# Expert weights loaded in two halves, two blocks of rows apart

**Trace summary.** The page is one execution under the profiler, slowest core; times in us unless marked ns, Lnnn a source line. Parts: engine busy times, 40 slices in busy tenths (PEclk is TensorE's granted clock), DMA queues, the critical chain, the costliest instruction groups (busy, mean ns, idle before and its releaser), DMA issues.

```text
span 1989.5 us, 53172 instructions
## 1 busy us (share of the span) xinstructions
PE 1698.6 (85%) x15276; PEld 1303.3 (66%) x15277; DVE 1430.7 (72%) x4591; ACT 1167.3 (59%) x3374; POOL 1015.9 (51%) x1504
## 2 busy tenths in 40 slices
PE   4958999970028886699999999999999999999996
PEld 3857888860017785566767777777777777677763
DVE  3877888867881112778888888888888888888872
ACT  3866888850003332346666667666676666666754
POOL 3312333330004433526667776667776677766564
PEclk9978999985559998599999999999999999999998
DMA  4200000000005453111101111011111011110000
GB/s 147 59 16 16 22 24 22 22 22 11 24 5 83 78 79 55 34 18 23 22 17 24 24 24 24 17 22 24 24 24 22 18 23 24 24 23 17 13 5 7
DMA packets 95940, 58.82 MB, mean 30 GB/s; under 512 B 16913, under 2 KB 88977, under 8 KB 95889
## 3 DMA queue, kind: packets, MB, share of 16 engines
q1 hardware_dynamic: 88080, 44.36, 7.7%
q0 software_dynamic: 6656, 13.64, 6.7%
q10 hardware_dynamic: 1152, 0.21, 0.1%
HBM read 44.28 MB, written 13.89 MB: 29 GB/s over the span
## 4 chain that ended last, share of the span: by engine, by line
PE 73%; DVE 10%; issue 4%; ACT 4%; POOL 4%; DMA 2%; DVEq 2%; POOLq 0%; ACTq 0%; SPq 0%
PE psP L1609 22%; PE psO L1451 11%; PE psS L1683 8%; PE psR L1443 7%; PE psS L1599 5%; PE psS L1435 4%; PE psS L1571 3%; ACT pT L1240 2%; DVE arena L939 2%; DMA rows_in<-h_rows,token 2%; PE psR L1581 2%; PE psO L1581 2%; PE psS L1631 2%; POOL arena L715 2%; PE psP L1504 1%
## 5 line engine op out<-in xcount | busy, mean ns | idle before, releaser
L1609 PE MATMUL psP<-w,xsT 128*128 128x384 f16 x3072 | 543.6, 327 | 2.3 <-DVE aoT L1219 1.1
L1609 PEld LDWEIGHTS psP<-w,xsT 128*128 128x128 f16 x3072 | 299.3, 98 | 187.8 <-issue 4.0
L715 POOL TENSOR_TENSOR arena<-arena 128x512 f32<-128x512 f32 x192 | 338.0, 1761 | 35.4 <-POOL arena L715 20.8
L1343 ACT ACTIVATE arena<-psS,rwz 128x128 f32<-128x128 f32 x1024 | 279.5, 400 | 61.6 <-POOL zsum L721 49.6
L1451 PE MATMUL psO<-vx,pT 128*64 128x18 f32 x4096 | 240.3, 214 | 1.5 <-ACT pT L1240 1.5
L1451 PEld LDWEIGHTS psO<-vx,pT 128*64 128x64 f32 x4096 | 227.5, 140 | 5.3 <-issue 1.2
L1240 ACT COPY pT<-psR 128x512 f32<-128x512 f32 x256 | 151.9, 593 | 126.8 <-PE psR L1443 126.4
L661 POOL DMA_INDIRECT rows_in<-h_rows,token x80 | 75.7, 947 | 240.6 <-DVE token L1056 144.4
L1443 PE MATMUL psR<-ident,es 128*128 128x128 f32 x1024 | 170.2, 290 | 14.4 <-ACT pT L1240 14.1
L779 DVE TENSOR_REDUCE mx<-psS 128x16 f32<-128x1024 f32 x128 | 156.7, 1224 | 34.6 <-issue 15.6
L1683 PE MATMUL psS<-wo,aoT 128*128 128x512 f16 x768 | 180.4, 385 | 0.9 <-DVE aoT L1219 0.9
(11 more groups left out here) (300 smaller groups left out, 3284.9 us busy)
## 6 DMA issues: line engine op xcount, KB each, us to landing
ctok<-in_ctx_dram SPq DMA_DIRECT2D x128, 64.0 KB, 1.8
vdup<-in_ctx_dram SPq DMA_DIRECT2D x128, 64.0 KB, 3.2
expert_rows<-rows_out SPq DMA_DIRECT2D x40, 128.0 KB
h_rows<-hres SPq DMA_DIRECT2D x32, 128.0 KB, 1.8
arena<-in_L_ffn_W_dram SPq DMA_DIRECT2D x16, 256.0 KB, 4.2
out_dram<-result SPq DMA_DIRECT2D x64, 64.0 KB, 2.5
fetched<-expert_rows,fetch_row POOLq DMA_INDIRECT x128, 3.5
rows_in<-h_rows,token POOLq DMA_INDIRECT x80, 4.1
```

The source lines that it names most:

```text
L715: pool.tensor_tensor(z[:, 0:4, :], z[:, 0:4, :], z[:, 4 * c:4 * c + 4, :], ALU.add).then_inc(z_half, 1)
L1343: w = act.activation(z[:, e, :], psS[:, c, (e % 4) * DM:(e % 4 + 1) * DM], ACT.Copy, scale=rwz[:, off % 2, e:e + 1])
L1609: w = pe.matmul(psP[:, 0:3 * DM], xsT[:, buffer, x_part, e, :], w16[:, w_part, e, :], start=(e == 0 and part == 0), stop=(e == E1 - 1 and ...
```

**Old kernel.**

- time, median of 3 runs: 1988.78 us
- time of the profiled execution: 1991.43 us
- its span: 1989.5 us
- TensorE busy (matmul): 1698.6 us, 85%
- VectorE, ScalarE, GpSimd busy: 1430.7, 1167.3, 1015.9 us
- granted TensorE clock, mean: 0.922
- gathers `rows_in<-h_rows,token`: 80, median 4.1 us from issue to landing
- weight transfers, 256 KB each: 16, median 4.2 us from issue to landing
- share of the chain that ended last: TensorE 73%, VectorE 10%, DMA 2%

**Task.**

```python
logits = x @ Wr + br
top_vals, top_idx = jax.lax.top_k(logits, 2)
w = jax.nn.softmax(top_vals, axis=-1)
kv, ki = jax.lax.top_k(key_mat, cap)              # cap = 1280 rows for each of 8 experts
xe = x[flat_tok[ki]]
h1 = jnp.einsum('ech,ehf->ecf', xe, W1) + b1[:, None, :]     # W1: 8 x 128 x 512
h1 = jax.nn.gelu(h1, approximate=False)
y = jnp.einsum('ecf,efh->ech', h1, W2) + b2[:, None, :]      # W2: 8 x 512 x 128
out = jnp.zeros_like(x).at[tok].add(y * gate)
```

**Patch.** A load of weights becomes two: part 0 brings the first half of the columns of `w1_sb`, two of the four pieces of `w2_sb` and both biases, part 1 the other halves. In the expert loop part 1 stands two blocks after part 0 in SyncE's program; ahead of the loop both parts of the first expert go out together. The semaphore of a load counts six transfers where it counted four, and the three engines that wait for it wait for all six.

```diff
-            def load_weights(k, j, done, ahead=0):
+            def load_weights(k, j, done, part, ahead=0):
 
                 one = bass.ds(k, 1)
+                cut = slice(part * F0 // 2, (part + 1) * F0 // 2)
+                fs = slice(part * FB // 2, (part + 1) * FB // 2)
                 after(sp, yrow_sb, done)
-                sp.dma_start(w1_sb[:, j, :], w1_d[ahead:][one, j].rearrange("o c f -> (o c) f")).then_inc(w_in[j], 16)
-                sp.dma_start(w2_sb[:, j, :, :], w2_d[ahead:][one, j].rearrange("o p f c -> (o p) f c")).then_inc(w_in[j], 16)
-                with nc.allow_non_contiguous_dma(reason="one bias per partition"):
-                    sp.dma_start(b1_sb[:, j, :], b1_d[ahead:][one, j].rearrange("o p f -> (o p) f")).then_inc(w_in[j], 16)
-                sp.dma_start(b2_sb[:, j, :], b2_d[ahead:][one, j].rearrange("o q c -> (o q) c").broadcast_to([P, DM])).then_inc(w_in[j], 16)
+                sp.dma_start(w1_sb[:, j, cut], w1_d[ahead:][one, j].rearrange("o c f -> (o c) f")[:, cut]).then_inc(w_in[j], 16)
+                sp.dma_start(w2_sb[:, j, fs, :], w2_d[ahead:][one, j].rearrange("o p f c -> (o p) f c")[:, fs]).then_inc(w_in[j], 16)
+                if part == 0:
+                    with nc.allow_non_contiguous_dma(reason="one bias per partition"):
+                        sp.dma_start(b1_sb[:, j, :], b1_d[ahead:][one, j].rearrange("o p f -> (o p) f")).then_inc(w_in[j], 16)
+                    sp.dma_start(b2_sb[:, j, :], b2_d[ahead:][one, j].rearrange("o q c -> (o q) c").broadcast_to([P, DM])).then_inc(w_in[j], 16)
 
             def two_experts(k, last):
                 for t in range(BLOCKS):
-                    if t == 1:
-                        load_weights(k, 1, k * BLOCKS)
-                    if t == XT + 2 and not last:
-                        load_weights(k, 0, k * BLOCKS + XT, ahead=1)
+                    if t in (1, 3):
+                        load_weights(k, 1, k * BLOCKS, t // 2)
+                    if t in (XT + 2, XT + 4) and not last:
+                        load_weights(k, 0, k * BLOCKS + XT, (t - XT) // 2 - 1, ahead=1)
                     if t >= 2:
                         store_rows(k, t - 2)
...
-            load_weights(0, 0, 0)
+            for part in range(2):
+                load_weights(0, 0, 0, part)
...
-                        dve.wait_ge(w_in[t // XT], k * 64 + 64 + C)
+                        dve.wait_ge(w_in[t // XT], k * 96 + 96 + C)
...
-                        act.wait_ge(w_in[j], k * 64 + 64 + C)
+                        act.wait_ge(w_in[j], k * 96 + 96 + C)
...
-                    pe.wait_ge(w_in[t // XT], k * 64 + 64 + C)
+                    pe.wait_ge(w_in[t // XT], k * 96 + 96 + C)
```

**Forecast.** TensorE was taken to pace the expert stage, sometimes waiting for gathers. Savings of 2.3, 1.1, 0.3 and 1.6 us, some 5 us, less about 1 us taken back, gave about 4 us off 1988.8: 1984.8 us, range 1979.5 to 1990.5.

**After the run.** About level: a run takes 0.46% less time than it did.

The kernel takes 1979.22 us, the median of 12 runs, against 1988.82 us for the kernel before in 12 runs beside it. The ratio is 0.9954, with a 95% interval of 0.9945 to 0.9963: about 9.1 us less (7 to 11). The profiled execution took 1979.65 us, with a span of 1977.8 us. All ratios here are of fast executions; the only slow one, of the kernel that cuts a load by partitions, took 6559.61 us, where its five others took 1979.04 to 1980.42.

What follows compares the result with a forecast made beforehand.

Steps and rivals of the forecast that it cites:

- SyncE's added issues: On SyncE, two DMA issues added per load of weights; said to be off the chain, with no cost counted.
- about 1 us was set down: Mid-run, second halves meet other gathers, which have 1.5 us of slack; about 1 us of the saving taken back.
- the 5.6 us that a mid-iteration gather was said to have held: Expert loop, mid-iteration: a block has about 5.6 us before TensorE feels a late gather.
- fewer bytes per burst, the rest two blocks later: Weight loads beside gathers: large pieces of each burst halved, second half about two blocks later; halved excess saves gather time.
- the waits behind an iteration's start: Just behind an iteration's start: gather asked for late, even the bare 4 us shows, so these waits stay.
- the gather of 6.37 us: Gather on the chain, issued as an expert's weights do; halving its excess over the median saves 1.1 us.
- the late gather in mid-iteration: Gather of 8.76 us beside a weight load; with its excess halved, lands in about 6.4 us and saves 2.3 us.
- the total of 24.7 us of waits: Expert stage: TensorE's seven waits for a gather, 18.6 + 6.1 us, the only place the change can matter.
- the slow products behind a wait: TensorE, one slow group of products behind a late gather, 3.31 us against 1.73; could go too, 1.6 us.

**Why the prediction had the direction and half the size.**

**The main cause.** TensorE waits for gathers that land late beside a load of weights, and they land sooner when the load is not issued as two 256 KB transfers half a microsecond apart. With w1 alone cut into two partition halves, back to back, everything else as before, the kernel took 1978.47 us against 1988.7 (ratio 0.9947, 0.9933 to 0.9961). That is the change's gain (0.9954) within the intervals. The distance of two blocks isn't needed: with both halves of each load issued together it took 1980.36 us against 1989.1. The gain lies in the expert stage: in one trace of each kernel, from its first gather to the end of its last product, it took 186.1 us before and 188.3 with w2 issued ahead of w1, but 174.7 to 178.3 us in the eight kernels that cut w1.

**Right: the place and the direction.** The prediction said that the change can matter only where TensorE waits for a gather in the expert stage, and forecast 1984.8 us, 4 us less. The time fell by about 9 us, to 1979.22 us, 0.3 us under the range's low end of 1979.5; by the ratio (0.9954 of 1988.8) it is 1979.6, just inside. No run shows a cost of SyncE's added issues. Second halves brought back 0.97 and 0.35 us of new waits, where about 1 us was set down; the gathers behind these took 6.65 and 6.03 us, so the 5.6 us that a mid-iteration gather was said to have held.

**Wrong: what of the change acts.** The prediction gave the gain to fewer bytes per burst, the rest two blocks later. With both halves issued together the gain stayed, so the direction came out right although one of the two reasons given for it was not needed. Nor does the place of the load explain it: with the uncut load of an iteration's start moved two blocks later the kernel took 1985.71 us (ratio 0.9987, 0.9978 to 0.9997), a small part of the gain, and new waits came in mid-iteration. Nor is it the length of the pieces in which rows move: w2 issued ahead of w1, with its shorter pieces (512 B and not 2 KB) at the head, took 1988.73 us (ratio 0.9999), and halves by partitions, with w1's pieces left at 2 KB, took 1979.66 us. The Trainium skill, DMA: Bandwidth & Descriptors, Queues, rings and completion order, says that a DMA engine takes turns between queues packet by packet; by that alone, w2 first might have helped, and the run shows no gain.

**Wrong: the waits behind an iteration's start were said to stay.** The prediction held that the gather is asked for late there and that the bare latency of about 4 us shows. They fell from 2.60, 2.73 and 5.16 us to 1.74, 1.67 and 3.88, by 3.2 us together; the waits in mid-iteration fell by 0.5 us on balance. Those gathers, too, met a load: they had landed in 3.81, 3.94 and 6.37 us and now do in 2.96, 2.88 and 5.09. Nor was 4 us bare latency: with the uncut load moved away from them, two of them landed in 2.46 and 2.44 us. Only the gather of 6.37 us had been counted, with 1.1 us, though it stands behind an iteration's start as well.

**Mis-sized: the late gather in mid-iteration.** It was to land in about 6.4 instead of 8.76 us and save 2.3 us. It landed in 7.26 us, and the wait fell from 3.17 to 1.67 us, by 1.5. And the total of 24.7 us of waits, from which the prediction started, held 8.16 + 2.65 us at the stage's head, which no load of the loop touches.

**Mis-sized: the slow products behind a wait.** One such group was counted, at 1.6 us. TensorE's busy time in the stage fell by 3.8 us (161.01 to 157.18 us for the same products). Eight products behind waits of 3.17 and 2.73 us had taken 3.47 and 3.16 us; behind 1.67 us each they took 1.94 and 1.89. During the products that took 3.47 and 3.16 us the granted clock was 0.54 and 0.58 of 2.4 GHz, mostly the lower of its two levels (1.2 GHz); after the shorter waits it was 1.00. The Trainium skill, TensorE: Matmul & The Clock Gate, Part 1, tells of a clock that is halved when the engine has been little busy; the trace agrees in kind, as the clock was low behind the waits of 3.17 and 2.73 us.

**What stays open.** Cutting w1 makes the first transfer smaller and also issues the load's bytes more slowly, as the same 512 KB take more issues. No run made whole transfers wait apart, so which of the two lets the gathers through was not settled. No run cut w2 alone. That the gain stays alike for halves and quarters is consistent with both.

**What to carry to other kernels.**

Where a latency-bound gather shares the DMA engines with bulk loads that have time to spare, try cutting the bulk transfers first: two halves of one transfer, issued back to back, brought here what a more careful spacing brought. Split a total of waits by where each stands before sizing a change from it, and add to each wait the slower products behind it, which here were worth as much as the waits themselves. Moving a burst without cutting it mostly moved the waits here.

**What the runs showed of the hardware that was not expected.**

- Smaller transfers gave a faster kernel: w1 as four transfers of 64 KB, 1977.65 us against 1987.93. The Trainium skill, DMA: Bandwidth & Descriptors, Rules for kernel authors, advises to coalesce many small transfers into one large one; here TensorE waited for a gather beside the load, and the measurement goes the other way.
- Partition halves took SyncE longer to issue: two of w1 took 1.19 us, two column halves 0.92 us.
- The gather at the second iteration's start landed in 2.46 us without a load beside it, in 3.81 us beside one that began with two transfers of 256 KB, and in 2.89 us where the first of these was cut into partition halves.
